# Rearranging the small work of a state-space stage: convolution, gates, softening and projection units at other passes

### What is the reference?

```python
def _ssm_forward(hidden_states, z, ...):            # hidden_states = ctx, z = layernorm(x)
    x = einsum('ed,bld->bel', in_proj_w, hidden_states)
    xc = causal_depthwise_conv(x, conv_w)           # 4 taps
    u = silu(xc + conv_b)
    x_dbl = einsum('ke,bel->bkl', x_proj_w, u)      # 16 rows dt_lo, 16 rows B, 16 rows C
    delta = softplus(einsum('er,brl->bel', dt_proj_w, dt_lo) + dt_proj_b)
    A = -exp(A_log)                                 # 512 channels x 16 states
    # for each t: state = state * exp(delta*A) + delta*u*B ;  y = sum over states of state*C
    y = (y + D * u) * silu(z)
x = x + _ssm_forward(ctx, layernorm(x), ...)
```

### Which lines change?

The 32 convolution products are spread over passes 4 to 14 instead of 4 to 19. The gates of the next batch move from passes 11, 15, 19, 22 to 10, 13, 16, 19. The exponential of the softening stands a pass before its logarithm (passes 2 and 26, logarithm in 3 and 27). In batch 0 the square root of the layer norm moves from pass 3 to 5 and the first four gates of z from pass 10 to 8 and 12. add_delta of the next batch moves from pass 27 to 28. In the last batch the units stand in passes 5 to 14 and 17 to 30 instead of 6 to 29, and are kept four passes later instead of three.

```diff
@@ -89,10 +89,12 @@
     LEAD = 2
     FULL, FULL_LAST = 4, 4
     LAST = TOTAL - PER
-    BEGIN, STEP = 4, 4
+    CONVOLVE_AT, CONVOLVE_FOR = 4, 11
+    GATES = (10, 13, 16, 19)
+    FIRST_Z = {8: 0, 12: 2}
     H, HD = 32, 16
     HV = HD + 1
-    UNIT_AT, KEPT_AFTER, KEY_SLOTS, VALUE_SLOTS = 6, 3, 4, 2
+    KEPT_AFTER, KEY_SLOTS, VALUE_SLOTS = 4, 4, 2
     keys, vals = early
     with ExitStack() as ctx:
         sp_ = Space(nc, ctx, "ssm")
@@ -147,6 +149,7 @@
         k_sent = [sem(f"k_sent{i}") for i in range(KEY_SLOTS)]
         v_sent = [sem(f"v_sent{i}") for i in range(VALUE_SLOTS)]
         units = [(nb, t, of) for nb in range(1, B) for t in range(NT) for of in ("keys", "values")]
+        unit_at = {j: i for i, j in enumerate((*range(5, 15), *range(17, 31)))}
 
         def steps(b, hh):
 
@@ -272,12 +275,12 @@
                                 pe.wait_ge(added, W * (half - 1) + w + 1)
                             nc.tensor.matmul(psY[:, w, :], skip[:, hh * W + w, :], u[:, b % 2, hh * W + w, :], start=True, stop=False)
                     if b + 1 < B:
-                        if j == BEGIN:
+                        if j == CONVOLVE_AT:
                             pe.wait_ge(ctx_in[b + 1], 16)
                             pe.wait_ge(tap_done, DC)
                             pe.wait_ge(padded, 1)
                         for m in range(DT * DC * CK):
-                            if j == BEGIN + m // (DC * CK) * STEP + m % (DC * CK) * STEP // (DC * CK):
+                            if j == CONVOLVE_AT + m * CONVOLVE_FOR // (DT * DC * CK):
                                 convolve(b + 1, m)
                         if j == 21:
                             project_states(b + 1)
@@ -292,8 +295,8 @@
                         else:
                             pe.wait_ge(hC_done[1], g + 1 - wholes(g + 1))
                         nc.tensor.matmul(psY[:, w, :], ident[:], hC[:, w, g % RC, :], start=False, stop=(n == DS - 1)).then_inc(summed, 1)
-                    if b == B - 1 and 0 <= j - UNIT_AT < len(units):
-                        project_unit(j - UNIT_AT)
+                    if b == B - 1 and j in unit_at:
+                        project_unit(unit_at[j])
                 turn(B * HALVES - 1)
 
             @block.scalar
@@ -328,10 +331,13 @@
                     act.wait_ge(abs_done, DT * nb + e + 1)
                     nc.scalar.activation(psI[:, e % 2, :], psI[:, e % 2, :], ACT.Relu, bias=par[:, e, DC + 1:DC + 2]).then_inc(relu_done, 1)
 
-                def soften(nb, hh):
+                def soften_first(nb, hh):
                     part = acc[:, hh * W:(hh + 1) * W, :]
                     act.wait_ge(abs_done, DT * nb + (hh + 1) * W)
                     nc.scalar.activation(part, part, ACT.Exp, scale=-1.0).then_inc(e_done, 1)
+
+                def soften(nb, hh):
+                    part = acc[:, hh * W:(hh + 1) * W, :]
                     act.wait_ge(e_done, steps(nb, hh))
                     nc.scalar.activation(part, part, ACT.Ln, bias=1.0).then_inc(l_done, 1)
 
@@ -377,6 +383,7 @@
                 send_states(0)
                 for e in range(W):
                     split_step(0, e)
+                soften_first(0, 0)
                 soften(0, 0)
                 act.wait_ge(A_done, 2)
                 for g, b, hh, n in passes():
@@ -395,17 +402,19 @@
                     if j == 1:
                         for e in range(W, DT):
                             split_step(b, e)
-                    if b == 0 and j == 3:
+                    if j == 2:
+                        soften_first(b, 1)
+                    if j == 3:
+                        soften(b, 1)
+                    if b == 0 and j == 5:
                         act.wait_ge(mv_done, 1)
                         nc.scalar.activation(rstd[:], mv[:, :, 1:2], ACT.Sqrt).then_inc(rooted, 1)
-                    if j == 3:
-                        soften(b, 1)
-                    if b == 0 and j == 10:
-                        for t in range(NT):
-                            gate_z(0, t)
+                    if b == 0 and j in FIRST_Z:
+                        for t in range(2):
+                            gate_z(0, FIRST_Z[j] + t)
                     if b + 1 < B:
-                        if j in (11, 15, 19, 22):
-                            e = (11, 15, 19, 22).index(j)
+                        if j in GATES:
+                            e = GATES.index(j)
                             gate_u(b + 1, e)
                             gate_z(b + 1, e)
                         if j == 24:
@@ -414,17 +423,19 @@
                         if j == 26:
                             for e in range(W):
                                 split_step(b + 1, e)
+                            soften_first(b + 1, 0)
                         if j == 27:
                             soften(b + 1, 0)
                     if b == B - 1:
-                        i = j - UNIT_AT - KEPT_AFTER
-                        if 0 <= i < len(units):
+                        i = unit_at.get(j - KEPT_AFTER)
+                        if i is not None:
                             keep_unit(i)
-                        if 1 <= i:
-                            send_unit(i - 1)
-                for i in range(HALVES * DS - UNIT_AT - KEPT_AFTER, len(units)):
-                    keep_unit(i)
-                    send_unit(i - 1)
+                            if i >= 1:
+                                send_unit(i - 1)
+                for j, i in unit_at.items():
+                    if j + KEPT_AFTER >= HALVES * DS:
+                        keep_unit(i)
+                        send_unit(i - 1)
                 send_unit(len(units) - 1)
                 for slots in (k_sent, v_sent):
                     for s in slots:
@@ -503,7 +514,7 @@
                 def gate_y(half):
                     b, hh = divmod(half, HALVES)
                     dve.wait_ge(summed, W * DS * (half + 1))
-                    dve.wait_ge(z_done, NT * (b + 1))
+                    dve.wait_ge(z_done, NT * (b + 1) + (1 if b == 0 else 0))
                     for w in range(W):
                         if half >= 1:
                             dve.wait_ge(turned, W * (half - 1) + w + 1)
@@ -559,9 +570,8 @@
                     if j == 6:
                         weigh_u(b, 1)
                     if b + 1 < B:
-                        if j == 27:
+                        if j == 28:
                             add_delta(b + 1, 0)
-                        if j == 28:
                             weigh_u(b + 1, 0)
                 gate_y(B * HALVES - 1)
                 add_results(B * HALVES - 1)
```

### What did one profiled run look like?

One profiled execution on the slowest core, in us unless ns is written; L12 is line 12 of the kernel. 1 busy time (PEld: TensorE's weight loads), 2 busy tenths in 40 slices (PEclk: granted clock), 3 DMA queues, 4 the chain that ended last, 5 costly groups with the idle time before them and its releaser, 6 DMA issues. The chain is left out here.

```text
span 1578.9 us, 18502 instructions
## 1 busy us (share of the span) xinstructions
PE 1404.1 (89%) x5788; PEld 557.4 (35%) x5788; DVE 1289.0 (82%) x1886; ACT 840.3 (53%) x1141; POOL 769.1 (49%) x631
## 2 busy tenths in 40 slices
PE   4799899898899668958998999999998888999998
PEld 1333333343344433322323233233333333343433
DVE  6888988988987797769996996996996798666654
ACT  3676566656543620012774575476476544656554
POOL 2998998998995252233531351350101233343342
PEclk8899999999999679978999999999999999999999
DMA  7454555545684988565413332421401400000000
GB/s 260 122 144 142 152 147 141 153 147 169 159 226 146 241 193 204 143 219 111 99 32 88 79 56 72 94 57 49 84 15 19 100 1 1 27 1 27 1 27 27
DMA packets 155441, 164.81 MB, mean 104 GB/s; under 512 B 95937, under 2 KB 95937, under 8 KB 154577
## 3 DMA queue, kind: packets, MB, share of 16 engines
q1 hardware_dynamic: 123200, 126.82, 30.1%
q0 software_dynamic: 7168, 25.17, 6.9%
q10 hardware_dynamic: 24976, 11.64, 2.9%
HBM read 140.07 MB, written 19.33 MB: 101 GB/s over the span
## 5 line engine op out<-in xcount | busy, mean ns | idle before, releaser
L1672 DVE TENSOR_REDUCE att_mx<-att_ring 128x1 f32<-128x512 f32 x512 | 320.0, 683 | 6.4 <-PE att_ring L1365 4.8
L1546 ACT ACTIVATE att_Pr<-att_psT 128x1024 f32<-128x1024 f32 x256 | 248.2, 1022 | 125.7 <-PE att_psT L1385 124.2
L444 POOL TENSOR_TENSOR ssm_dBu<-ssm_du,ssm_BC 128x1024 f32<-128x1024 f32 x128 | 303.8, 2385 | 18.8 <-DVE ssm_du L480 17.0
L294 PE MATMUL ssm_psY<-ssm_hC,ident 128*128 128x512 f32 x512 | 243.8, 609 | 19.0 <-DVE ssm_hC L500 13.1
L1930 POOL TENSOR_TENSOR mlp_both<-mlp_first,mlp_third 128x512 f32<-128x512 f32 x88 | 126.3, 1436 | 215.9 <-ACT mlp_first L2050 105.9
L394 ACT ACTIVATE ssm_dA<-ssm_delta,ssm_negA 128x512 f32<-128x512 f32 x256 | 165.0, 681 | 123.2 <-DVE ssm_hC L500 121.7
L545 DVE TENSOR_TENSOR_SCAN ssm_dA<-ssm_dA,ssm_dBu 128x512 f32<-128x512 f32 x160 | 192.1, 1218 | 29.8 <-ACT ssm_dA L394 27.3
L2164 DVE SCALAR_TENSOR_TENSOR mlp_first<-mlp_psQ,mlp_s_gu,mlp_first 128x512 f32<-128x512 f32 x176 | 131.7, 748 | 95.3 <-ACT mlp_first L2050 85.6
L1983 PE MATMUL mlp_psD<-mlp_Wd,mlp_hT 128*128 128x512 f32 x352 | 158.2, 593 | 2.9 <-DVE X L2111 2.9
L294 PEld LDWEIGHTS ssm_psY<-ssm_hC,ident 128*128 128x128 f32 x512 | 97.7, 195 | 155.6 <-issue 105.4
L1970 PE MATMUL mlp_psQ<-mlp_xh,late_Vgu 128*128 128x512 f16 x352 | 135.0, 383 | 15.7 <-DVE mlp_first L2164 12.9
(11 more groups left out here) (294 smaller groups left out, 2139.3 us busy)
## 6 DMA issues: line engine op xcount, KB each, us to landing
ssm_BC<-bc_rows SPq DMA_DIRECT2D x128, 512.0 KB, 4.8
moe_W<-in_masksT POOLq DMA_DIRECT2D x32, 512.0 KB, 9.3
late_words<-in_gate_upT SPq DMA_DIRECT2D x32, 176.0 KB, 4.0
X<-in_x SPq DMA_DIRECT2D x4, 1024.0 KB, 10.6
rows<-moe_XP SPq DMA_DIRECT2D x4, 1024.0 KB, 15.0
vals<-ssm_v_out ACTq DMA_DIRECT2D x12, 272.0 KB, 4.3
att_V<-vals SPq DMA_DIRECT2D x3, 1088.0 KB, 5.4
keys<-ssm_zs ACTq DMA_DIRECT2D x12, 256.0 KB, 4.6
```

The lines of the kernel that those rows point to most:

```text
L294: nc.tensor.matmul(psY[:, w, :], ident[:], hC[:, w, g % RC, :], start=False, stop=(n == DS - 1)).then_inc(summed, 1)
L444: nc.gpsimd.tensor_tensor(dBu[:, g % RB], du[:, b % 2, hh * W:(hh + 1) * W, :], BC[:, g % RING, 0, :].unsqueeze(1).broadcast_to([P, W, S]) ...
L1546: nc.scalar.activation(Pr[:, i % NP_], psT[:, i % 2], ACT.Exp).then_inc(exp_done, 1)
L1672: nc.vector.tensor_reduce(mx[:, m % 3, qt, row_order(j)], bank(("score", i)), AX.X, ALU.max, negate=True).then_inc(maxed, 1)
```

### How fast was the old version?

| | |
|---|---|
| time, median of 3 runs | 1582.05 us (1581.58 to 1583.11) |
| the profiled execution: its own time | 1580.69 us |
| span of the profile | 1578.9 us |
| mean granted TensorE clock | 0.947 |
| busy: PE, DVE, ACT, POOL | 89%, 82%, 53%, 49% |
| passes of the state-space stage | from about 42 us to 503 us |
| its last addition to X | 510 us |

### Faster or slower?

Change in run time: +0.41%.

The kernel after takes 1589.9 us (median of 5 runs, 1585.3 to 1591.3), the kernel before 1582.9 us beside it: a ratio of 1.0041 (95% interval 1.0027 to 1.0056), 7 us. The forecast was 1584.7 us, 1580 to 1589: the direction is right, the size is too small. The median lies 0.9 us above the range, about as much as the kernel before was slower here than in the forecast's table (1582.05 us).

What follows compares the result with a forecast made beforehand. VectorE was taken to set the state-space stage's pace, stopping only where another engine is late. Batch terms -1.8 + 3.6 + 2.8 - 1.7, about +3 us, gave 1584.7 us, between 1580 and 1589.

Steps and rivals of the forecast that it cites:

- a sum of +2.9 us: Whole state-space stage: -1.8 for batch 0, +3.6 and +2.8 for batches 1 and 2, -1.7 for batch 3, given as about +3 us.
- the products in front of gate_y: First halves of batches 1 and 2: eight more convolution products, 6.9 us, lengthen the gate_y halt from 4.54 to about 11.4.
- Batch 3 was put at -1.7 us: Batch 3, first half: one unit fewer runs close to the half's end, -1.7 us.
- the halt behind ScalarE: Second halves of batches 0 to 2: pass 19's gates find their products ready, so VectorE's 3.97 us wait goes.
- +0.7 us for add_delta: Second halves: add_delta no longer covers the logarithm and table loads, 1.2 us exposed, about 0.5 returned by the shorter ScalarE block.
- The two claims on batch 3: Batch 3: first half -1.7 us from one unit fewer near its end; second half stays bound by TensorE, with as many units.
- Batch 0 was forecast at +1.5 and -3.3 us: Batch 0: halt before 105.08 grows about 1.5 us; the later part gives -4.0 + 0.7; given as -1.8 in all.
- the 3.48 us halt: Batch 0: the square root no longer holds pass 4, so 3.48 us vanish and the convolution starts that much earlier.

### Why was the prediction right in its direction and too small?

**The step that failed.** The forecast added up a sum of +2.9 us; the traces show 10.5, the medians 7. Its largest term, the products in front of gate_y, held. Two others did not. Batch 3 was put at -1.7 us, on the count that one unit fewer stands before the half's end, with nothing in its second half; measured were 0 and +1.7. And weigh_u beside GpSimd was put at nothing; measured were some +1.5 us in each of batches 0 and 1.

**The main cause, right in mechanism and size.** The kernel is slower because eight convolution products per batch moved in front of gate_y, where VectorE waits for the half's last sum of TensorE. The forecast gave them 6.9 us in a half in which TensorE has no gap; measured were 7.6 and 6.9 us in batches 1 and 2, and VectorE's waits at gate_y rose from 4.5 to 9.5 us in each. With seven of the eight left out these halves lost 6.7 and 5.6 us again and the kernel took 0.9934 of the time before instead of 1.0041; with only the convolution and its gates changed it took 1.0069. TensorE after, at the end of batch 1's first half (two records are one product):

```profile
219.48 2.74 PE L220 MATMUL ssm_psI<-ssm_ctxP,ssm_w_tap 128*128 128x512 f32 x6
222.06 1.88 PE L297 MATMUL ssm_psY<-ssm_hC,ident 128*128 128x512 f32 x4
223.78 1.88 PE L220 MATMUL ssm_psI<-ssm_ctxP,ssm_w_tap 128*128 128x512 f32 x4
225.49 3.60 PE L297 MATMUL ssm_psY<-ssm_hC,ident 128*128 128x512 f32 x8
```

From row to row without a gap: 2.58 us for three products, 1.72 for two, as the forecast had it (the one pair in its rows, the first behind a wait, took 1.80). VectorE had been waiting at gate_y for 9.54 us when the last of these sums was there.

**What comes back was sized too high.** The forecast had -4.0 us for the halt behind ScalarE and +0.7 us for add_delta in each second half, -3.3. The waits for ScalarE did fall so (in batch 1 from 4.85 to 1.46 us, -3.4), but the second halves of batches 0 and 1 gained 1.9 us only: weigh_u, with the same work in the same pass, took 3.4 us instead of 1.9, because GpSimd was running a longer product when it came. GpSimd after, in batch 1, beside VectorE's weigh_u from 270.12 to 273.53:

```profile
268.87 1.29 POOL L462 TENSOR_TENSOR ssm_hC<-ssm_dBu,ssm_BC 128x512 f32<-128x512 f32 x1
270.10 2.35 POOL L455 TENSOR_TENSOR ssm_dBu<-ssm_du,ssm_BC 128x1024 f32<-128x1024 f32 x1
275.86 1.27 POOL L462 TENSOR_TENSOR ssm_hC<-ssm_dBu,ssm_BC 128x512 f32<-128x512 f32 x1 [3.41 <-DVE ssm_dBu L556]
```

weigh_u ends 1.08 us behind GpSimd's product (270.10 + 2.35 = 272.45). In the kernel before it ended 1.07 us behind one too (264.76 + 1.93 against 264.35 + 1.27), only a shorter one that had begun earlier. In batch 2, where GpSimd stood still for 0.94 us for a DMA, weigh_u took 1.23 us, and that half gained 4.9 us. The Trainium skill says in "GPSIMD Engine Reference", section Specifications, that GpSimd shares its SBUF interfaces with VectorE and that VectorE instructions with two SBUF inputs contend with it; the trace agrees, with 3.41 against 1.23 us for the same product.

**The two claims on batch 3 were wrong.** "One unit fewer runs close to the half's end" was a miscount. A unit stands behind the identity product of its pass, so the unit of pass 15 never held that half's last sum; passes 6 to 14 held nine units before it, passes 5 to 14 hold ten. Forecast -1.7, measured 0 (55.7 us in both: behind the tenth, in pass 5, TensorE still had 0.72 us to wait for GpSimd, so it delayed nothing). And the second half, forecast unchanged because TensorE does as much, got 1.7 us longer: the unit of pass 15 used to run while TensorE waited for gate_y and the addition to X, and now TensorE only has the transposes there, with 0.78 and 2.76 us of idle time before and behind them. After:

```profile
459.90 1.25 PE L253 MATMUL ssm_psY<-ident,ssm_yo 128*128 128x128 f32 x8 [0.78 <-DVE ssm_yo L521]
463.92 2.41 PE L276 MATMUL ssm_psY<-ssm_u,ssm_skip 128*128 128x512 f32 x4 [2.76 <-DVE X L529]
466.12 4.91 PE L297 MATMUL ssm_psY<-ssm_hC,ident 128*128 128x512 f32 x8
470.87 1.88 PE L246 MATMUL ssm_psI<-ssm_u,ssm_ctxP 128*128 128x512 f32 x4
```

Before:

```profile
450.15 1.88 PE L243 MATMUL ssm_psI<-ssm_u,ssm_ctxP 128*128 128x512 f32 x4
451.87 1.04 PE L250 MATMUL ssm_psY<-ident,ssm_yo 128*128 128x128 f32 x8
455.12 1.99 PE L273 MATMUL ssm_psY<-ssm_u,ssm_skip 128*128 128x512 f32 x4 [2.21 <-DVE X L518]
456.94 1.88 PE L294 MATMUL ssm_psY<-ssm_hC,ident 128*128 128x512 f32 x4
```

The two skip products from 463.92 take 2.20 us instead of 1.82, the four identity products from 466.12 take 4.75 instead of 3.43: together the whole 1.7 us. The stretch in the kernel after, with the granted clock behind the busy time:

```profile
466.00:471.00 5.00, 5.00 (x10) 0.72 0.50 139
471.00:519.00 48.00, 48.00 (x113) 1.00 0.54 171
```

In the kernel before the same stretch, 456 to 460 us, has 1.00. So part of it ran at 1.2 GHz instead of 2.4. The Trainium skill describes in "TensorE: Matmul & The Clock Gate", Part 1, that the gate sets the clock by how busy TensorE has been of late, and these rows agree. With the units alone moved the second half was 1.5 us longer, with the same drop (0.57 from 458 to 462 us), but the total was 0.9996 of that before: in the total the 1.7 us are not shown. A lower clock also goes with 0.7 us of batch 1's first half, whose first 16 identity records ran at 0.85 instead of 1.00 and took 8.09 us to the next row instead of 7.40; why is not shown.

**Batch 0** was forecast at +1.5 and -3.3 us in its halves, and came to +2.2 and -1.9: the convolution did start earlier (add_delta at 57.95 instead of 60.54 us) and the 3.48 us halt vanished. That the halt at gate_y grew by 1.3 us, close to the forecast's 1.5, is luck. VectorE's shift took 5 us longer, for the reason told at the end, and came out of that halt; in the kernel with add_delta put back, where the shift took 2.04 us, the halt was 5.27 instead of 2.23 us.

**Added up**, on the traces: 3.4 us from batch 3, 1.4 us from each weigh_u of batches 0 and 1 and 0.8 us back in batch 2, 1.4 us in the first halves of batches 0 and 1, 1.0 us before the first scan. That is, but for roundings, the way from the forecast +2.9 to 10.5 us between two executions. The medians differ by 7, and which of these terms is smaller in the other executions is not known.

**Not independent.** Putting the convolution and its gates alone back to their old passes does not help (1.0049), nor does add_delta alone (1.0040); with both back the kernel takes 0.9988 of the time before (0.9975 to 1.0001). With the old convolution, add_delta in pass 28 makes the second halves 3.7, 3.6 and 2.9 us longer; with the new one it costs nothing. The forecast priced the two as a sum.

### What carries over to other kernels?

Spreading preparatory work earlier helps only where the engine that does it has gaps before the next point that waits for it: add up that engine's work up to the point, with the order inside a pass. A filler behind the last awaited product was free here, and with it TensorE kept its full clock over the wait; without it the next products ran at 0.72 and took 1.7 us more. When parts of a change meet in the same stretch, undo them one by one and together before a part is blamed.

### What did the runs show of the hardware that was not expected?

VectorE's two instructions of the stage with two SBUF inputs, weigh_u and the shift, do not run slower beside GpSimd's products: they wait until a GpSimd instruction ends, and the profile counts that as busy. The clearest case is the 128x16 shift of batch 0. It took 0.61 us before and 5.56 us after, from 62.18 to 67.74 us, behind three GpSimd instructions in a row (the last ends at 67.70):

```profile
61.82 2.35 POOL L455 TENSOR_TENSOR ssm_dBu<-ssm_du,ssm_BC 128x1024 f32<-128x1024 f32 x1
64.13 1.27 POOL L462 TENSOR_TENSOR ssm_hC<-ssm_dBu,ssm_BC 128x512 f32<-128x512 f32 x1
65.35 2.35 POOL L455 TENSOR_TENSOR ssm_dBu<-ssm_du,ssm_BC 128x1024 f32<-128x1024 f32 x1
```

In the kernel with the convolution back it took 2.02 us and ended 0.03 us behind a single one (VectorE, then GpSimd):

```profile
61.45 2.02 DVE L567 SCALAR_TENSOR_TENSOR ssm_shift<-ssm_mv,ssm_rstd 128x16 f32<-128x16 f32 x1
```

```profile
61.08 2.36 POOL L455 TENSOR_TENSOR ssm_dBu<-ssm_du,ssm_BC 128x1024 f32<-128x1024 f32 x1
```

The 5 us cost next to nothing in the kernel after, since TensorE held that half's end anyway (halt 2.23 us; with add_delta put back in pass 27, where the shift took 2.04 us, the halt was 5.27 and the half 64.5 us long instead of 65.0). With the old convolution they did cost: with convolution and add_delta both back the shift took 5.56 us again, gate_y had no halt, and the half took 61.9 us, against 58.8 with the convolution alone back and a shift of 2.02. It goes the other way too: GpSimd's 128x1024 product that began at 265.57 us in the kernel before, while weigh_u ran (264.76 to 266.69), took 3.32 us instead of 2.35. The scans, with one input in PSUM, kept their 1.2 us throughout.
